# Three edge passes of a graph kernel: a changed order of TensorE's work in two, another division of the work in the third

### What does this kernel compute?

```python
# layer 1
msgs = h[src]
agg = segment_sum(msgs, dst, n) * norm_dst[:, None]
out = relu(agg @ weight + bias)

# layer 2; _bn needs mean and variance over all edges before the next step
h = concatenate([x[row], edge_attr], axis=1)          # 32 + 32
h = _lrelu(_bn(h, m1_g1, m1_b1) @ m1_w1 + m1_c1)      # first edge pass
h = _lrelu(_bn(h, m1_g2, m1_b2) @ m1_w2 + m1_c2)      # second edge pass
h = _bn(h, m1_g3, m1_b3) @ m1_w3 + m1_c3              # applied to the node sums
agg = segment_sum(h, col, num_segments=n)
```

### Which lines change?

In layer 1, TensorE does the last `collect` group of a body ahead of the unit's node sums. In layer 2's first pass, the first pair's product moves behind the last `collect` group, its constant and maximum move into the next body, and the turned unit is held as two halves of 256 edges on 128 partitions instead of 512 edges on 64, so its product is four matmuls of 256 columns into two halves of a bank. In the second pass the constant is added on TensorE by a bf16 product of a matrix of ones with the constant's row cut into three bf16 parts, ScalarE makes 0.1 z and the squares, VectorE takes the maximum of both and sums the squares, the node sums follow two pairs behind the second product with their two units in the two halves of the partitions, and the loops go four pairs at a time. GpSimd has no work left there.

```diff
@@ -492,7 +492,7 @@
                 if not (isinstance(t, int) and t == 0):
                     v.wait_ge(added, i * BU + u if narrow else t)
                 w = acc[0:rows, bass.ds(n0, W if narrow else P)]
-                v.tensor_tensor(w, w, bank[0:rows, 0:W] if narrow else bank[0:rows, j * P:(j + 1) * P],
+                v.tensor_tensor(w, w, bank[lo:lo + rows, 0:W] if narrow else bank[lo:lo + rows, j * P:(j + 1) * P],
                                 ALU.add).then_inc(added, 1)
 
         def gather_loop(pool, table, rows_of, idx, idx_in, gathered, rows_free):
@@ -985,6 +985,8 @@
 
                         def unit(i, u):
                             later = not (isinstance(i, int) and i == 0)
+                            if u == BU - 1:
+                                collect(i, u)
                             pe.wait_ge(hots, MIX * i + u + 1)
                             pe.wait_ge(gathered[u], 16 * TJ * (i + 1))
                             window_sums(i, sum_slot(u), lambda j: [rows[:, u, j, :]], oh[:, u % 2])
@@ -992,7 +994,8 @@
                                 fold_quarters(i - 1)
                             if u == 1 and later:
                                 turn_sums(i - 1)
-                            collect(i, u)
+                            if u < BU - 1:
+                                collect(i, u)
                         flow(pe, unit, bodies=MIXED)
                         fold_quarters(MIXED - 1)
                         turn_sums(MIXED - 1)
...
@@ -1262,7 +1266,9 @@
                     def store_turn(i):
                         sp.wait_ge(turn_z1, i + 1)
                         sp.sem_inc(sp_go, 1)
-                        sp.dma_start(z1_dram[:, bass.ds((i * MIX + BU) * U, U)], z1_turn[:]).then_inc(stored[2], 16)
+                        for h in range(2):
+                            sp.dma_start(z1_dram[:, bass.ds((i * MIX + BU) * U + h * (U // 2), U // 2)],
+                                         z1_turn[h * 64:(h + 1) * 64, :]).then_inc(stored[2], 16)
 
                     def unit(i, u):
                         if u % 2 == 0:
...
@@ -1355,8 +1361,13 @@
                         pe.wait_ge(ea_turn_in, 16 * (i + 1))
                         if later(i):
                             pe.wait_ge(turn_zc, i)
-                        pe.matmul(ps[5][0:64, :], w_turn[:], chosen[:], start=True, stop=False)
-                        pe.matmul(ps[5][0:64, :], w_ea[:], ea_turn[:], start=False, stop=True).then_inc(turn_z, 1)
+                        o = [ps[5][h * 64:(h + 1) * 64, 0:U // 2] for h in range(2)]
+                        for h in range(2):
+                            pe.matmul(o[h], w_turn[:], chosen[:, h * (U // 2):(h + 1) * (U // 2)], start=True, stop=False)
+                        for h in range(2):
+                            last = pe.matmul(o[h], w_ea[:], ea_turn[:, h * (U // 2):(h + 1) * (U // 2)],
+                                             start=False, stop=True)
+                        last.then_inc(turn_z, 1)
 
                     def unit(i, u):
                         if u == 0 and later(i):
@@ -1367,7 +1378,7 @@
                         if u == 0 and later(i):
                             product(i - 1, 1)
                             turn_product(i - 1)
-                        if u == 2:
+                        if u == BU - 1:
                             product(i, 0)
                     flow(pe, unit, bodies=MIXED)
                     turn(MIXED - 1, 1)
@@ -1392,20 +1403,20 @@
                         a.wait_ge(turn_z, i + 1)
                         if later(i):
                             a.wait_ge(turn_z1, i)
-                        a.activation(zc_turn[:], ps[5][0:64, :], ACT.Identity, bias=const[0:64, :]).then_inc(turn_zc, 1)
+                        a.activation(zc_turn[:], ps[5][:, 0:U // 2], ACT.Identity, bias=const[:]).then_inc(turn_zc, 1)
 
                     def unit(i, u):
                         if u == 0 and later(i):
+                            add_const(i - 1, 0)
                             copy(i - 1, 1)
                         if u == 1 and later(i):
                             add_const(i - 1, 1)
                             turn_const(i - 1)
                         if u == 2:
                             copy(i, 0)
-                        if u == 3:
-                            add_const(i, 0)
                     a.wait_ge(set_up, 1)
                     flow(a, unit, bodies=MIXED)
+                    add_const(MIXED - 1, 0)
                     copy(MIXED - 1, 1)
                     add_const(MIXED - 1, 1)
                     turn_const(MIXED - 1)
@@ -1458,35 +1469,34 @@
 
                     def turn_out(i, counted=True):
                         if later(i):
-                            v.wait_ge(stored[2], 16 * i)
+                            v.wait_ge(stored[2], 32 * i)
                             v.wait_ge(turn_stats, i)
                         v.wait_ge(turn_zc, i + 1)
                         lrelu(v, z1_turn[:], zc_turn[:]).then_inc(turn_z1, 1)
                         if counted:
                             v.wait_ge(turn_z1, i + 1)
-                            v.bn_stats(st[0:64, bass.ds(pairs_low + i, 1), :].rearrange("p a s -> p (a s)"),
+                            v.bn_stats(st[:, bass.ds(pairs_low + i, 1), :].rearrange("p a s -> p (a s)"),
                                        z1_turn[:]).then_inc(turn_stats, 1)
 
-                    def unit(i, u, whole=True):
+                    def unit(i, u):
                         mask(i, u)
                         if u == 0 and later(i):
                             choose(i - 1)
+                            pair_out(i - 1, 0)
                         if u == 1 and later(i):
                             pair_out(i - 1, 1)
                         if u == 2 and later(i):
                             turn_out(i - 1)
-                        if u == 3:
-                            if whole:
-                                pair_out(i, 0)
-                            else:
-                                pair_out(i, 0, 64, LAST)
-                    flow(v, unit, last=lambda i, u: unit(i, u, False), bodies=MIXED)
+                    flow(v, unit, bodies=MIXED)
                     choose(MIXED - 1)
+                    pair_out(MIXED - 1, 0, 64, LAST)
                     pair_out(MIXED - 1, 1, 0)
                     turn_out(MIXED - 1, False)
                     v.wait_ge(stats, pairs_low)
                     v.wait_ge(turn_stats, turns)
-                    step(v.tensor_copy(st[0:64, pairs_low + turns:UNITS, :], st[64:P, 0:pairs_low - 1, :]))
+                    both = pairs_low + turns
+                    step(v.tensor_copy(st[0:64, both:both + pairs_low - 1, :], st[64:P, 0:pairs_low - 1, :]))
+                    step(v.tensor_copy(st[0:64, both + pairs_low - 1:blocks, :], st[64:P, pairs_low:both, :]))
                     v.bn_aggr(cols[0:64, MEAN:MEAN + 2], st[0:64].rearrange("p a s -> p (a s)"))
         fold(64, 64, m1w[1][0:64, :], 5, 6, c_rows[:, 0, :], m1w[1][64:65, :])
         clear_sum(64)
@@ -1495,20 +1505,22 @@
...
+        PAIRS = 4
+        assert UNITS // 2 % PAIRS == 0
-            ones = local(own, "ones", [65, P])
-            c2 = local(own, "c2", [P, 64])
-            zc = local(own, "zc", [P, 2, TJ, 2, 64])
+            ones = local(own, "ones", [P, P], BF16)
+            c2_cut = local(own, "c2_cut", [65, 3, 64], BF16)
+            c2_left = local(own, "c2_left", [65, 64])
+            c2 = local(own, "c2", [P, 2, 64], BF16)
+            tenth = local(own, "tenth", [P, 2, 2 * TJ * 64])
-            z2_sq = local(own, "z2_sq", [P, 2 * TJ * 64])
+            z2_sq = local(own, "z2_sq", [P, 2, 2 * TJ * 64])
...
@@ -1522,48 +1534,47 @@
                 @block.tensor
                 def _(pe):
                     pe.wait_ge(set_up, 1)
-                    pe.matmul(ps[6][:, 0:64], ones[64:65, :], m1w[1][64:65, :], start=True, stop=True).then_inc(c2_spread, 1)
 
                     def program(narrow):
                         def sums(i, k):
-                            wait_pairs(pe, z2_done, i, k)
-                            wait_pairs(pe, hots, i, k)
-                            wait_pairs(pe, added, i, k, 2, 2 * adds(narrow))
-                            for h in range(2):
-                                window_products(pe, ps[2 + 2 * k + h], 64, lambda j: [z2[:, k, j, h, :]],
-                                                oh[:, k, h * TJ:(h + 1) * TJ], narrow).then_inc(summed, 1)
+                            wait_units(pe, z2_done, i, k, bu=PAIRS)
+                            wait_units(pe, hots, i, k, bu=PAIRS)
+                            wait_units(pe, added, i, k, 2, 2 * adds(narrow), PAIRS)
+                            s = k % 2
+                            for j in range(TJ):
+                                for h in range(2):
```

(153 more changed lines are left out.)

### What does the profiler show before the change?

One profiled execution on the slowest core, in us unless ns is written; L12 is line 12 of the kernel. 1 busy time (PEld: TensorE's weight loads), 2 busy tenths in 40 slices (PEclk: granted clock), 3 DMA queues, 4 the chain that ended last, 5 costly groups with the idle time before them and its releaser, 6 DMA issues. The chain is left out here.

```text
span 9690.5 us, 184872 instructions
## 1 busy us (share of the span) xinstructions
PE 8338.6 (86%) x44922; PEld 3949.3 (41%) x45259; DVE 6950.4 (72%) x15891; ACT 2145.5 (22%) x5635; POOL 6494.0 (67%) x6446
## 2 busy tenths in 40 slices
PE   5889888885899999968999999766568999999998
PEld 3333333332444444444444444355523444444443
DVE  4666666666666666655555555689859999999998
ACT  1222222221000000001111111100024444444444
POOL 2777777774777777736777777577606666666665
PEclk9897888897999999979999999999969999999999
DMA  3222222223222222222333333322201111111111
GB/s 79 66 67 66 68 67 67 67 67 47 39 41 41 41 41 41 41 25 57 69 70 71 70 71 69 64 74 74 64 18 35 35 35 35 35 35 35 35 35 34
DMA packets 680818, 506.50 MB, mean 52 GB/s; under 512 B 376556, under 2 KB 519213, under 8 KB 680622
## 3 DMA queue, kind: packets, MB, share of 16 engines
q1 hardware_dynamic: 457710, 404.30, 15.7%
q0 software_dynamic: 192512, 99.64, 8.5%
q10 hardware_dynamic: 30528, 1.74, 0.2%
HBM read 436.89 MB, written 68.10 MB: 52 GB/s over the span
## 5 line engine op out<-in xcount | busy, mean ns | idle before, releaser
L1814 POOL DMA_INDIRECT rows<-h_table,idx x1664 | 1573.0, 945 | 807.8 <-issue 777.3
L508 POOL DMA_INDIRECT rows<-h_table,idx x1664 | 1643.9, 988 | 604.5 <-issue 491.9
L1315 POOL DMA_INDIRECT rows<-h_table,idx x1344 | 1354.6, 1008 | 633.9 <-issue 400.7
L946 POOL DMA_INDIRECT rows<-h_table,idx x1344 | 1385.0, 1030 | 516.1 <-issue 395.0
L1331 PE MATMUL banks<-big 128*128 128x512 bf16 x6132 | 1409.2, 380 | 83.4 <-DVE chosen L1445 55.8
L968 PE MATMUL banks<-big 128*128 128x512 bf16 x6131 | 1382.5, 380 | 26.7 <-issue 25.9
L1870 PE MATMUL banks<-w2m,hid 128*128 128x384 f32 x3328 | 1274.5, 513 | 81.0 <-ACT hid L1825 76.7
L1331 PEld LDWEIGHTS banks<-big 128*128 128x128 bf16 x6300 | 603.4, 98 | 878.6 <-issue 214.0
L1139 DVE SCALAR_TENSOR_TENSOR z<-zc 128x512 f32<-128x512 f32 x376 | 370.8, 986 | 710.1 <-ACT zc L1389 710.1
L968 PEld LDWEIGHTS banks<-big 128*128 128x128 bf16 x6300 | 597.6, 99 | 689.7 <-issue 4.5
L799 DVE TENSOR_TENSOR_SCAN run<-keep,run,banks 32x512 f32<-32x512 f32 x415 | 525.5, 1266 | 491.9 <-PE banks L714 490.8
(11 more groups left out here) (251 smaller groups left out, 11636.5 us busy)
## 6 DMA issues: line engine op xcount, KB each, us to landing
rows<-h_table,idx POOLq DMA_INDIRECT x6016, 2.4
dst_b<-in_dst_row SPq DMA_DIRECT2D x416, 128.0 KB
z<-z_dram SPq DMA_DIRECT2D x416, 128.0 KB, 2.6
dist<-in_dist SPq DMA_DIRECT2D x416, 128.0 KB
feat<-in_eaT SPq DMA_DIRECT2D x752, 64.0 KB
z_dram<-z SPq DMA_DIRECT2D x336, 128.0 KB
keep<-keep_dram SPq DMA_DIRECT2D x416, 64.0 KB
by_edge<-in_eaT SPq DMA_DIRECT2D x416, 64.0 KB, 1.9
```

The costliest lines, as they stand in the source:

```text
L508: pool.indirect_dma_start(out=rows_of(u, j), out_offset=None, in_=table, in_offset=bass.IndirectOffsetOnAxis(ap=idx[:, u // 2, (u % 2) * T ...
L946: pool.indirect_dma_start(out=rows[:, u, j, :], out_offset=None, in_=h1_table, in_offset=bass.IndirectOffsetOnAxis(ap=idx[:, u // 2, (u % ...
L1315: pool.indirect_dma_start(out=rows[:, u // 2, j, u % 2, :], out_offset=None, in_=h_table, in_offset=bass.IndirectOffsetOnAxis(ap=idx[:, u ...
L1814: pool.indirect_dma_start(out=rows[:, u, j, :], out_offset=None, in_=h_table, in_offset=bass.IndirectOffsetOnAxis(ap=idx[:, u // 2, (u % 2 ...
```

### What were the times without the change?

| what | value |
|---|---|
| median of 3 runs | 9692.12 us |
| profiled execution, its own time | 9692.32 us |
| its span | 9690.5 us |
| mean granted TensorE clock | 0.938 |
| busy: PE / PEld / DVE / ACT / POOL | 86 / 41 / 72 / 22 / 67 % |
| 2330 to 4290 us (holds layer 1's mixed pass): PE, DVE, POOL busy | 1739.48, 1215.04, 1384.98 us |
| 4400 to 6345 us (holds layer 2's first pass): PE, DVE, POOL busy | 1815.93, 1115.26, 1399.48 us |
| 6345 to 7000 us (layer 2's second pass): PE, DVE, POOL busy | 412.51, 589.03, 458.85 us |

### What was expected?

It took gathers to bound layer 1, TensorE and then gathers layer 2's first pass, and VectorE's chain its second. Terms 0 - 50 - 150 + 5 = -195 us gave 9500 us, range 9440 to 9580.

### What happened to the run time?

Faster: a run takes 3.5% less time than it did.

The changed kernel takes 9352.31 us (median of 4 runs, 9348.78 to 9357.23) against 9692.37 us before: a ratio of 0.9652, 95% interval 0.964 to 0.9665. It is 340 us faster, where 195 were forecast. The two profiled executions have spans of 9347.6 and 9690.5 us, and the 342.9 us between them split as follows. The borders are starts of instructions: the first and the last making of `chosen` in each mixed pass, and the first and the last second product.

What follows compares the result with a forecast made beforehand.

Steps and rivals of the forecast that it cites:

- Second pass of layer 2: Layer 2's second pass: a pair falls from 3.54 to 2.8 us once GpSimd is empty, 150 us less.
- two-pair round: Layer 2's second pass: sums, second product, ScalarE's scaling and maximum span two pairs with about 5.5 us of work.
- term of 0.4 us: Layer 2's second pass: estimated TensorE time for four short bf16 matmuls, within 2.7 us in all.
- First pass of layer 2: Layer 2's first pass: only GpSimd's slack is won before its gathers bind, about 50 us less.
- GpSimd's slack: Layer 2's first pass: GpSimd's waits for TensorE's transposes less ordinary gaps, 27 us in 1000.
- TensorE's savings: Layer 2's first pass: turned product drops to about 1.1 us, wait for `chosen` hidden; over 1.5 us a body.
- floor of the gathers: Layer 2's first pass: GpSimd's gathers bind once its slack is won, limiting the gain to about 50 us.
- Layer 1, forecast 0: Layer 1's mixed pass: gathers set the pace, so hiding TensorE's waits gains 0, at most 10 us.
- Set-up: Setting up costs about 5 us more.
- strongest way to end slower: Layer 2's second pass: ScalarE's switches or the two-pair round stall a pair to over 4.5 us; kernel about 9840 us; slower: 0.02.

### Why the forecast of 195 us fell short of 340

**Main cause.** Two passes of layer 2 give nearly all of the 340 us: the second 181.5, the first 139.3. The largest single part is GpSimd falling silent in the second pass. With GpSimd's squares and VectorE's wait for them left out of the kernel before, and nothing else changed, that kernel took 9579.61 us against 9687.23, 107.6 us less, and VectorE's maximum and one-hot columns fell from means of 1214 and 1096 ns to 684 and 681. With useless GpSimd operations put into the changed kernel it went from 9352.31 to 9408.01 us. So GpSimd's work lengthens VectorE's even where they share no data. The Trainium skill, "SBUF — State Buffer", section "Who interferes with whom", says that only the port pair shared by these two engines causes contention, and as a lock. This case's traces agree that there is contention: 680 ns became 1271 beside an unrelated GpSimd operation, while the maximum of a PSUM and an SBUF operand stayed at 691. The first pass gains because TensorE, which sets its body, gives up 1.68 us in each; there the forecast was furthest off.

**Second pass of layer 2, forecast 150 us less, measured 181.5.** The mechanism was named rightly, VectorE's operations at 0.69 us once GpSimd is empty. The term that was mis-sized is TensorE's: the forecast kept the node sums at 1.14 us a pair, 2.7 us in all, and let the two-pair round end at 2.8. They take 0.69 us, because their two units now lie in different halves of the partitions and run side by side, and a pair takes 2.64 us. With the two units in one half again, the sums took 1.15 us, a pair 2.86 us and the kernel 9396.03 us. The forecast had used that effect for the first pass and not carried it over to the second. Its term of 0.4 us for the constant's four bf16 products stood on no row; the second product took 1.16 us before and 1.50 us with the constant, so 0.34. (3.54 us a pair less its 2.8 would be 0.74 and 154 us; it wrote 0.72 and 150.) The lag of two pairs, put back to one, is worth only 19 us (2.74 us a pair). With GpSimd silent and the rest as before, a pair still took 3.00 us, and VectorE waited 0.58 us of it ahead of its adds, where it had waited 0.14; the cause of that wait stays open. So the 0.88 us saved a pair are 0.52 for GpSimd and 0.36 for the rest. Of that rest the halves (0.22) and the lag (0.09), each undone alone in the changed kernel, account for most; the new order of VectorE's operations was not tried alone.

**First pass of layer 2, forecast 50 us less, measured 139.3. This is the step that failed.** The forecast said that of the 1.5 us which TensorE gives up in a body only GpSimd's slack is won before the gathers bind, and it counted that slack as GpSimd's written waits for TensorE, 27 us in 1000 or 0.6 us a body. TensorE's savings were forecast well: the turned product fell from 2.07 to 1.23 us, and the 0.68 us wait for `chosen` vanished. But the floor of the gathers was not where it was put: the whole 1.68 us came off the body, 21.73 to 20.05. With the turned unit whole again the pass took 69.3 us longer and the kernel 9423.59 us; with the first pair's product put back the pass took 69.5 us longer and the kernel 9408.94 us. Together that is 138.8 of the 139.3 us.

The mean gather fell from 1002 to 946 ns with the body, so that 16 of them and their gaps take 20.05 us instead of 20.9. In the kernel before, most gathers take 0.94 to 0.95 us. The long ones nearly all start shortly after one of VectorE's maxima has started:

```profile
5310.06 0.95 POOL L1315 DMA_INDIRECT rows<-h_table,idx  x1 [0.30 <-issue]
5311.02 0.69 DVE L1139 SCALAR_TENSOR_TENSOR z<-zc 128x512 f32<-128x512 f32 x1 [4.39 <-ACT zc L1389]
5311.31 1.22 POOL L1315 DMA_INDIRECT rows<-h_table,idx  x1 [0.30 <-issue]
...
5312.84 1.05 POOL L1315 DMA_INDIRECT rows<-h_table,idx  x1 [0.30 <-issue]
```

The second gather starts 0.29 us into the maximum and reads 1.22. In 4600 to 5600 us of the kernel before 86 of 737 gathers took 1.1 us or more. Of these, 82 started 0.09 to 0.30 us into such a maximum, and all 82 ended about 1.5 us after its start, however late they had started. Another 42 gathers that started in the first 0.02 us of a maximum were not lengthened. In the changed kernel no gather took 1.1 us.

How far that lengthening is a cost of the gathers, and how far slack in another place, shows in three bodies. In the changed kernel (20.05 us) TensorE is busy for 989.60 of 1000 us. With the turned unit whole again a body took 20.88 us, TensorE was busy for 989.85 of 1000 us, and the gathers read 1000 ns. With the first pair's product put back it took 20.89 us, TensorE was busy for 957.37 us and waited 32.5 for `chosen`, and they read 999. So in each the body is TensorE's work and its wait for `chosen`, and TensorE waited for no rows in any: TensorE set the body. Its body rose by 0.83 us for 0.84 us of longer product in the one, and by 0.84 us in the other, 0.68 of waiting and 0.16 of longer busy time. The lengthening of the gathers (16 x 0.054 = 0.86 us) rose with it, whatever they ran into: with the product put back all 93 long ones in 1000 us started inside a maximum; with the turned unit whole only 26 of 49 did, and the other 23, of 2.1 us each, started while VectorE made masks. The gathers thus seem to run ahead until a start meets an operation of VectorE that holds it. That last step is argued from the equal sizes, not shown by a run of its own, and what the 2.1 us ones wait for stays open. The Trainium skill, "SBUF — State Buffer", section "SBUF: two separate sides", says that while VectorE runs an operation in a 2-port mode GpSimd is locked out of the shared ports and cannot write the descriptors of its own DMAs. That the maximum runs in such a mode no run shows; gathers that are held until a fixed time after its start look like such a lock. The undisturbed pace, 16 x (0.946 + 0.307) = 20.05 us, is what the changed kernel runs at: both engines are full there.

**Layer 1, forecast 0, at most 10 us, measured 23.8.** The forecast said that GpSimd gathers without a pause here and so sets the pace. It is the same misreading of a gather that waits for nobody. TensorE's wait for `chosen` ahead of the quarters, 0.43 us a body, went away. What it waits for rows rose. Its waits in 2500 to 4000 us, before:

```profile
PE banks L481 <- DMA rows<-h_table,idx: 32.0, 69, 0.8
PE banks L977 <- DVE chosen L1060: 30.5, 70, 0.4
PE banks L968 <- issue: 22.2, 140, 0.2
```

After:

```profile
PE banks L481 <- DMA rows<-h_table,idx: 47.4, 108, 0.9
```

So the gathers do bind here in part: TensorE's idle time in these 1500 us fell only from 85.3 to 58.0 us, as its wait for rows rose by 15.4. The mean gather fell from 1024 to 1006 ns, 0.29 us in 16, which is the 0.28 us that a body lost. Which of the two led stays open; no run changed this pass alone.

**Set-up**, forecast 5 us more, measured 11.0. The ten added small steps of VectorE ahead of the second pass and the larger statistics of the first cost about twice the guess. With the turned unit whole, and so the statistics small again, the stretch was 2 us shorter (46.8 against 48.8 us from the last `chosen` to the first second product). ScalarE's alternation of scaling and squaring, the forecast's strongest way to end slower, did not slow the pass: they took 0.60 and 0.62 us each, and from 6110 to 6640 us VectorE waited only 2.8 us for ScalarE.

### What carries over to other kernels?

When an asynchronous issuer such as GpSimd's gathers shows no waits, it may still have slack: look at the spread of one instruction's time. If some read 0.94 us and some 1.2 to 1.4, take the shortest for the floor and see what the long ones collide with. Before moving elementwise work onto GpSimd beside a busy VectorE, count what it adds to VectorE's own operations: here two operations a pair cost 0.94 us of VectorE's time. And wherever a matmul writes 64 rows or fewer, check whether its neighbour can write the other half.

### What did the runs show of the hardware?

- Two f32 products into different halves of the output partitions overlap also when they are very short: sixteen records of 128x64 took 0.69 us alternating between halves and 1.14 to 1.15 us in one half. The weight loads went with them, from 1.01 to 0.55 us a pair. For 256 columns, four records of one step took 0.65 us.
- GpSimd and VectorE stretch each other. GpSimd's 128x512 operations read 1.37 us back to back beside VectorE, and 1.04 for the square alone in the kernel before. Of VectorE's operations one that reads two SBUF operands was stretched (0.68 to 1.27 us), one with a PSUM operand was not (0.69). The one-hot columns, from two SBUF operands as well, were stretched in the kernel before (1.50 us) and not beside the added work (0.68 us), where they start before the GpSimd operation they overlap. That the overlap in time decides is thus likely, but no run moved it alone.
- A gather of GpSimd that starts 0.09 to 0.30 us into a 0.69 us maximum of VectorE ends about 1.5 us after the maximum's start (1.2 to 1.4 us long, against 0.94); one that starts in its first 0.02 us is not lengthened.
